# Node-ordered edges with a segmented running maximum, bf16 look-ups in the attention sums, and a 16-bit edge ordering, in a four-layer graph network

### What is the reference?

```python
h = (x_flat @ W_gat).reshape(M, HEADS, NUM_EXPERTS)      # 4 heads of 4
a_src = (h * att_src).sum(-1)
a_dst = (h * att_dst).sum(-1)
e = jax.nn.leaky_relu(a_src[src] + a_dst[dst], negative_slope=0.2)
e_max = jax.ops.segment_max(e, dst, num_segments=M)
ee = jnp.exp(e - e_max[dst])
denom = jax.ops.segment_sum(ee, dst, num_segments=M)
alpha = ee / (denom[dst] + 1e-16)
msg = h[src] * alpha[:, :, None]
agg = jax.ops.segment_sum(msg, dst, num_segments=M).reshape(M, HEADS * NUM_EXPERTS) + b_gat
...
agg = jax.ops.segment_sum(msg[edge_src], edge_dst, num_segments=x.shape[0])   # layer one
```

### What does the change do?

Layer one's `NodeOrder` takes the node number (times 128) and the place in the tile apart, so that each fits bf16. ScalarE makes the diagonals and compares by Sign, TensorE spreads two bf16 terms and adds the signs up by a product with ones, and VectorE is left with one comparison and the copy. In layer two `gat_edges` is rewritten: it orders the attention's edges by the same steps, gathers in that order, turns keys and scores, runs a segmented maximum by a scan along the edges of 20 tiles times five words, turns it back, and picks each node's last edge by a product. Its loop is written out in full. `gat_sums` casts the 0/1 matrix to bf16 on ScalarE, turns that, and looks up the node's scores as three bf16 parts, which VectorE adds; its 0/1 matrix for five tiles is made by one instruction.

```diff
 # sum_edges, ScalarE
-            run_slots(act, Q, NB, [(0, number)] + ([(2, scale)] if weighted else []))
+            run_slots(act, Q, NB, [(0, number)] + ([(2, scale)] if weighted else [])
+                      + ([] if beside is None else beside.scalar_phases(act)))
...
 # NodeOrder
+    def scalar_phases(self, act):
...
+            for k in range(K):
+                ins = nc.scalar.activation(self.diag[:, j % 2, k, :], self.ident_b[:], ACT.Copy, scale=self.high[:, bass.ds(q * K + k, 1)])
+            ins.then_inc(self.diag_made, 1)
...
+            for k in range(K):
+                ins = nc.scalar.activation(self.sign[:, j % 2, k, :], self.own_p[:, j % 2, k * 128:(k + 1) * 128], ACT.Sign,
+                                           bias=self.less_own[:, bass.ds(q * K + k, 1)])
+            ins.then_inc(self.signs_made, 1)
+        return [(4, make_diag), (5, compare)]
...
-            nc.tensor.matmul(self.own_p[:, j % 2, :], self.core.ones[:], self.diag[:, j % 2, :, :].rearrange("p k e -> p (k e)"),
-                             start=True, stop=True).then_inc(self.own_made, 1)
+            nc.tensor.matmul(self.own_p[:, j % 2, :], self.ones_b[:], self.diag[:, j % 2, :, :].rearrange("p k e -> p (k e)"),
+                             start=True, stop=False)
+            nc.tensor.matmul(self.own_p[:, j % 2, :], self.ones_b[0:1, :], self.own_row[:], start=False, stop=True).then_inc(self.own_made, 1)
+        def rank(q, j):
...
+            for k in range(K):
+                ins = nc.tensor.matmul(self.moved_p[:, j % 2, 256 + k:257 + k], self.sign[:, j % 2, k, :], self.ones_b[:, 0:1], start=True, stop=True)
+            ins.then_inc(self.ranks_made, 1)
...
-        return [(0, spread_own), (2, move)]
+        return [(1, spread_own), (2, rank), (3, move)]
...
-            v.tensor_tensor(lower, self.own_p[:, j % 2, :].rearrange("p (k e) -> p k e", k=K),
-                            self.own[:, bass.ds(q * K, K)].unsqueeze(2).broadcast_to(wide_k), ALU.is_lt)
-            dve.drain()
-            v.tensor_reduce(self.rank[:], lower, AX_X, ALU.add)
-            dve.drain()
...
-        return [(0, make_diag), (3, keep), (1, order)]
+        return [(4, keep), (3, order)]
...
+def run_static(count, phases):
+    for i in range(count + max(lag for lag, _ in phases)):
+        for lag, phase in phases:
+            if 0 <= i - lag < count:
+                phase(i - lag)
...
 # gat_edges, new; ordering as in NodeOrder
+    K, S = 4, 5
+    Q, NS, TS = ET_GAT // K, ET_GAT // (K * S), K * S
...
+            for t in range(ET_GAT):
+                if t % K == 0:
+                    pool.wait_ge(kept, t // K + 1)
+                if t % TS == 0 and t >= R * TS:
+                    pool.wait_ge(collected, t // TS - R + 1)
+                nc.gpsimd.indirect_dma_start(
+                    out=gathered_rows[:, t, 0:20], out_offset=None, in_=table,
+                    in_offset=bass.IndirectOffsetOnAxis(ap=index[:, t:t + 1].bitcast(U32), axis=0)).then_inc(gathered[t // TS % R], 16)
...
+            run_static(Q, [(9, ends_set(move_keys)), (0, make_diag), (1, compare), (8, ends_set(collect)), (10, ends_set(move_back))])
...
+                for k in range(K):
+                    ins = nc.tensor.matmul(out_p[0:TP, b % 2, 5 * k:5 * k + 5], pick[:, b % 2, k, :], back_s[:, b // S % 2, b % S * K + k, :],
+                                           start=True, stop=True)
+                ins.then_inc(out_made, 1)
+            run_static(Q, [(9, ends_set(turn)), (0, spread_own), (1, rank), (2, move), (10, ends_set(turn_back)), (16, choose)])
...
+                v.tensor_tensor(mine[:, 1:128], keys[:, 1:128], keys[:, 0:127], ALU.not_equal)
+                dve.drain()
+                v.tensor_scalar(step[:], mine[:, 0:128], -FAR, None, ALU.mult)
+                dve.drain()
+                first = (s % 2) * 256 + 128
+                v.tensor_tensor_scan(scanned[:, s % 2, :], step[:], turned_p[0:5 * TS, first:first + 128], -FAR, ALU.add, ALU.max)
+                dve.drain()
+                v.tensor_tensor(scanned[:, s % 2, :], scanned[:, s % 2, :], mine[:, 1:129], ALU.mult).then_inc(scanned_done, 1)
...
+                for k in range(K):
+                    mine = best[:, bass.ds(groups[k], 1), :]
+                    v.scalar_tensor_tensor(mine, out[:, k:k + 1, 0:4], absent[:, k:k + 1], mine, ALU.add, ALU.max)
+                    last_drain = dve.drain()
+                last_drain.then_inc(taken, 1)
+            run_static(Q, [(9, ends_set(scan)), (2, order), (3, keep), (4, ends_set(widen)), (15, mark), (17, take)])
...
 # gat_edges before: what is gone
-                for k in range(K):
-                    v.tensor_tensor(score[:, j % 2, k, :, :], other[:, k:k + 1, :].broadcast_to([128, 4, TP]),
-                                    rows[:, j, k, 16:20].unsqueeze(2).broadcast_to([128, 4, TP]), ALU.add)
...
-                v.tensor_reduce(top[:], turned_p[0:TP, :, :, :], AX_X, ALU.max)
...
 # gat_sums
-                    ins = nc.tensor.transpose(turned_p[0:TP, j % 2, k * 128:(k + 1) * 128], pick[:, j, k, :], core.ident[:])
+                    ins = nc.tensor.transpose(turned_p[0:TP, j % 2, k * 128:(k + 1) * 128], pick_b[:, j % 2, k, :], ident_b[:])
...
-                    ins = nc.tensor.matmul(node_p[:, j % 2, k * 8:(k + 1) * 8], pick_t[:, j % 2, k, :], node_scores[:, bass.ds(groups[k], 1), :],
+                    ins = nc.tensor.matmul(node_p[:, j % 2, k * 24:(k + 1) * 24], pick_t[:, j % 2, k, :], node_parts[:, bass.ds(groups[k], 1), :],
...
+                nc.scalar.copy(pick_b[:, j % 2, :, :], pick[:, j, :, :]).then_inc(cast, 1)
...
-                for k in range(K):
-                    v.tensor_scalar(pick[:, j, k, :], core.col[:, 0:TP], records[:, bass.ds(q * K + k, 1), 1], None, ALU.is_equal)
-                dve.drain().then_inc(picked, 1)
+                v.tensor_tensor(pick[:, j, :, :], core.col[:, 0:TP].unsqueeze(1).broadcast_to([128, K, TP]),
+                                records[:, bass.ds(q * K, K), 1:2].broadcast_to([128, K, TP]), ALU.is_equal).then_inc(picked, 1)
...
+                v.tensor_reduce(node[:], node_p[:, j % 2, 0:24 * K].rearrange("p (k s i) -> p k s i", k=K, i=3), AX_X, ALU.add)
+                dve.drain()
```

More of the change, by code:

```diff
@@ new lines, in scalar_phases, with make_diag, compare @@
+    def scalar_phases(self, act):
+        nc, K = self.core.nc, self.K
+        def make_diag(q, j):
+            if isinstance(q, int) and q == 0:
+                act.wait_ge(self.ready, 1)
+            reuse(act, self.own_made, q, j, 2, self.unroll)
+            for k in range(K):
+                ins = nc.scalar.activation(self.diag[:, j % 2, k, :], self.ident_b[:], ACT.Copy, scale=self.high[:, bass.ds(q * K + k, 1)])
+            ins.then_inc(self.diag_made, 1)
+        def compare(q, j):
+            act.wait_ge(self.own_made, q + 1)
+            reuse(act, self.ranks_made, q, j, 2, self.unroll)
+            for k in range(K):
[3 more added lines that the diff above has]
+        return [(4, make_diag), (5, compare)]
@@ new lines, in vector_phases @@
+        v.tensor_scalar(self.less_own, self.records[:, 0:ET_MAIN, 1], -128.0, self.core.row[:, 0:1], ALU.mult, ALU.subtract)
+        v.tensor_scalar(self.pair[:, :, 0], self.records[:, 0:ET_MAIN, 0], -HALF_N, None, ALU.add)
+        v.tensor_copy(self.pair[:, :, 1], self.records[:, 0:ET_MAIN, 1])
+        v.tensor_copy(self.ident_b[:], self.core.ident[:])
+        v.memset(self.ones_b[:], 1.0)
+        v.tensor_copy(self.own_row[:].rearrange("p (k e) -> p k e", k=K), self.core.col[0:1, :].unsqueeze(1).broadcast_to([1, K, 128]))
@@ L1686, in order @@
+        v.tensor_scalar(self.twice_col[:], self.core.col[:], 2.0, -127.0, ALU.mult, ALU.add)
+        v.memset(self.shift[:, :, 0], HALF_N)
+        v.memset(self.shift[:, :, 1], 0.0)
+        dve.drain().then_inc(self.ready, 1)
+        def order(q, j):
+            dve.wait_ge(self.ranks_made, q + 1)
             reuse(dve, self.moved, q, j, 2, self.unroll)
-            v.tensor_tensor(self.perm[:, j % 2, :, :], self.core.col[:].unsqueeze(1).broadcast_to(wide_k),
-                            self.rank[:].unsqueeze(2).broadcast_to(wide_k), ALU.is_equal)
@@ L1911, in _ @@
             dve.drain().then_inc(done, 1)
+def run_static(count, phases):
[3 more added lines that the diff above has]
+                phase(i - lag)
 def gat_edges(core, name, table, records, edge_group, gathered_rows, best):
     nc = core.nc
[L1918 to L1947, removed]
-                for k in range(K):
[L1949 to L1973, removed]
-                for k in range(K):
[L1975 to L1994, removed]
-                    v.tensor_tensor(score[:, j % 2, k, :, :], other[:, k:k + 1, :].broadcast_to([128, 4, TP]),
-                                    rows[:, j, k, 16:20].unsqueeze(2).broadcast_to([128, 4, TP]), ALU.add)
[L1997 to L2001, removed]
```

(180 more changed lines are left out.)

87 lines of the change are left out of this document (51 added, 36 removed).

### Where does the old version spend its time?

One profiled execution on the slowest core, in us unless ns is written; L12 is line 12 of the kernel. 1 busy time (PEld: TensorE's weight loads), 2 busy tenths in 40 slices (PEclk: granted clock), 3 DMA queues, 4 the chain that ended last, 5 costly groups with the idle time before them and its releaser, 6 DMA issues. The chain is left out here.

```text
span 9630.7 us, 116377 instructions
## 1 busy us (share of the span) xinstructions
PE 5618.2 (58%) x23243; PEld 4037.5 (42%) x23244; DVE 5051.2 (52%) x13202; ACT 1713.1 (18%) x5158; POOL 4336.0 (45%) x4372
## 2 busy tenths in 40 slices
PE   2735776366777665886663346583545555455644
PEld 1114224364555433775563345472333333333343
DVE  8944665426665325776426653424545545455442
ACT  1012553230001212443220000030000000000121
POOL 4647662135552343661434310044757747577013
PEclk6968898686777757997876655596767777677777
DMA  0011331222221121221000000023333423333012
GB/s 11 4 37 25 91 89 34 67 74 85 66 66 31 50 70 59 84 85 27 11 18 5 4 2 0 0 77 97 105 96 105 103 75 105 96 105 103 21 47 89
DMA packets 318762, 557.66 MB, mean 58 GB/s; under 512 B 111730, under 2 KB 206452, under 8 KB 318196
## 3 DMA queue, kind: packets, MB, share of 16 engines
q0 software_dynamic: 190848, 444.00, 17.7%
q1 hardware_dynamic: 127732, 111.69, 3.6%
HBM read 483.88 MB, written 69.69 MB: 57 GB/s over the span
## 5 line engine op out<-in xcount | busy, mean ns | idle before, releaser
L495 PE MATMUL l_edges_psum<-l_edges_rows,l_edges_pick 128*125 128x256 f32 (+1 forms) x4160 | 1527.1, 531 | 1107.4 <-issue 682.3
L495 PEld LDWEIGHTS l_edges_psum<-l_edges_rows,l_edges_pick 128*125 128x125 f32 x4160 | 1039.1, 262 | 1544.8 <-issue 1128.2
L521 DVE TENSOR_TENSOR l_conv_sums<-l_conv_sums,l_edges_psum 125x257 f32 (+1 forms) x1664 | 702.1, 422 | 917.6 <-issue 508.6
L459 POOL DMA_INDIRECT l_edges_rows<-l_rows,l_edges_index x832 | 815.1, 980 | 664.5 <-ACT l_edges_index L471 224.4
L459 POOL DMA_INDIRECT l_edges_rows<-l_table_edges,l_edges_index x832 | 789.2, 949 | 354.6 <-issue 244.9
L521 DVE TENSOR_TENSOR l_sums<-l_sums,l_edges_psum 125x512 f32 (+1 forms) x832 | 460.0, 553 | 395.0 <-issue 281.4
L198 POOL DMA_INDIRECT src_groups_record_slots<-src_groups_rec_s,src_groups_slot_s x400 | 518.8, 1297 | 231.6 <-issue 116.6
L1752 POOL DMA_INDIRECT l_edges_rows<-l_messages,l_edges_index x416 | 415.1, 998 | 333.9 <-ACT l_edges_index L1764 215.8
L495 PE MATMUL l_edges_psum<-l_edges_scaled,l_edges_pick 128*125 128x512 f32 x832 | 435.3, 679 | 192.6 <-DVE l_edges_pick L511 171.7
L1976 PE MATMUL l2f_edges_turned_p<-ident,l2f_edges_score 128*125 128x128 f32 x1120 | 239.7, 404 | 457.1 <-DVEq L2007 425.9
L459 POOL DMA_INDIRECT l_edges_rows<-l_table_nodes,l_edges_index x416 | 394.7, 949 | 244.5 <-issue 123.3
(11 more groups left out here) (892 smaller groups left out, 11592.8 us busy)
## 6 DMA issues: line engine op xcount, KB each, us to landing
l_edges_rows<-l_rows,l_edges_index POOLq DMA_INDIRECT x832, 2.7
l_edges_rows<-l_table_edges,l_edges_index POOLq DMA_INDIRECT x832, 2.8
l0f_e_w<-in_L_ffn_W SPq DMA_DIRECT2D x16, 512.0 KB, 9.9
l_edges_rows<-l_messages,l_edges_index POOLq DMA_INDIRECT x416, 2.8
l_edges_rows<-l_table_nodes,l_edges_index POOLq DMA_INDIRECT x416
l_edges_rows<-l_table_mid,l_edges_index POOLq DMA_INDIRECT x416, 2.8
src_groups_record_slots<-src_groups_rec_s,src_groups_slot_s POOLq DMA_INDIRECT x400, 2.6
l_rows<-l_norm_out_s SPq DMA_DIRECT2D x50, 125.0 KB
```

The source lines that it names most:

```text
L459: nc.gpsimd.indirect_dma_start(out=rows[:, j, k, 0:D], out_offset=None, in_=table, in_offset=bass.IndirectOffsetOnAxis(ap=index[:, j, k:k ...
L495: ins = nc.tensor.matmul(psum[0:TP, j % NP, k, 0:W], pick[:, j % 4, k, :], source, start=True, stop=True)
L521: v.tensor_tensor(total, total, psum[0:TP, j % NP, k, 0:W].unsqueeze(1), ALU.add)
```

### How fast was the old version?

| | us |
|---|---|
| median of three runs | 9634.39 (9632.0 to 9635.46) |
| the profiled execution, its own time | 9632.58 |
| its span in the profile | 9630.7 |
| VectorE busy / TensorE busy, whole span | 5051.2 / 5618.2 |
| layer one: ordering matrices made, first to last start | 2232.0 to 3033.8 |
| attention's scores spread (`gat_edges`), first to last start | 5032.0 to 5691.1 |
| granted TensorE clock, 2225 to 3040 / 5024 to 5695 / 5695 to 6230, of 1 | 0.72 / 0.62 / 0.50 |

### What was predicted before the run?

Three consecutive stages were to shorten: layer one to its cost alone, `gat_edges` by relieving VectorE, `gat_sums` from TensorE-bound to VectorE-bound. Savings of 170, 230 and 160 us sum to 560, taken as 530: 9100 us, between 9000 and 9200.

### Did it help?

Run time went down by 6.4%.

The changed kernel takes 9021.8 us (median of four runs, 9019.5 to 9022.3) against 9634.0 us before. The ratio is 0.9364, with a 95% interval of 0.9348 to 0.9380: 612 us, or 6.4%, are gone. The profiled execution's span is 9020.2 us.

A forecast was written before the change was run, and what follows sets the result against it.

The forecast's parts named there:

- All three savings: Three stages run one behind the other, so savings add up: layer one 170 us, `gat_edges` 230 us, `gat_sums` 160 us.
- The 30 us taken off the sum for hand-offs: Whole kernel: the sum of 560 us is taken as 530, since hand-offs between four engines seldom overlap as planned.
- three VectorE instructions of 0.69 us per batch, 214 us: Layer one's ordering: the change takes these off VectorE, 214 us of 104 batches.
- TensorE's passes: Layer one's ordering: the change halves or better these passes; no time was given for it.
- to what it costs alone, 640 us: Layer one: the stage falls from about 810 us to the loop without ordering, 395 us busy plus 245 us idle.
- the bound named for afterwards: `gat_edges`: VectorE's new work takes an estimated 5 to 6 us for each of 70 batches; gathers would take 350 us.
- Fill and tail: `gat_edges`: estimated at 40 us, within the 440 us forecast for the stage.
- The rival that would have made it slower: `gat_edges`: batches run one hand-off after the other, 13 us times 70, 910 us; whole 9870 us; slower 0.03.
- TensorE's short 16-bit passes: `gat_sums`: the transpose and two look-up passes shrink to short 16-bit ones; the two adding passes stay.
- the bound, TensorE before and VectorE at 6.5 us after: `gat_sums`: TensorE at half clock binds before, about 525 us; then VectorE, 6.5 us for each of 56 batches, 365 us.

### Why was the prediction right in the whole, and which of its steps failed?

The prediction was 9100 us, between 9000 and 9200; 9021.8 us were measured. Its direction held, and in two of the three stages so did its reason for what was slow before. All three savings were mis-sized: 170, 230 and 160 us were forecast for layer one, `gat_edges` and `gat_sums`, and 270, 283 and 60 were measured. That the sum came close is in part luck, since the 100 us too few in layer one and the 100 us too many in `gat_sums` cancel each other. The 30 us taken off the sum for hand-offs moved it away from the result.

**The main cause.** Two stages whose pace VectorE's work had set became stages that GpSimd's gathers set. Layer one's stage with the ordering gave 270 us and `gat_edges` gave 283 us of the 612; `gat_sums` gave the other 60. In both, GpSimd now issues a gather every 1.25 us with almost no break: 416 of them are 520 us of layer one's stage, and 280 are 350 us of `gat_edges`. The Trainium skill's page "Perfetto Trace Analysis", section "What 'DMA-bound' means", names as one kind of DMA-bound kernel that in which the issuing engine's sequencer track is solid DMA slices. The trace agrees but for the short gaps: 119 of GpSimd's 127 idle us in layer one are the 0.3 us between one gather and the next.

**Layer one: right cause, half of it missing.** The prediction took three VectorE instructions of 0.69 us per batch, 214 us, to be what held the stage, and named TensorE's passes beside them without a price. When those three instructions were put back into the changed kernel as work that nobody waits for, it took 9277.7 us, 256 us more. But when instead all of the ordering's matrices were made 32-bit again, with VectorE relieved, it took 9292.7 us, 271 us more: TensorE was then busy in all of a stretch of 505 us inside the stage, since the change gives it two products per batch that the kernel before did not have. Both parts are needed. Waits at hand-offs were not the main cause: spreading the old ordering over one more batch made its stage 47 us longer.

**Layer one: the size.** The step that failed was that the stage would fall "to what it costs alone, 640 us". That 640 was the busy time of the same loop without ordering, 395 us, plus all idle time ahead of its gathers, 245 us. Of this only 123 us are the gaps between gathers; 118 us are a single wait before the loop's first gather, which belongs to the stage ahead of it. The tile's own instructions show the true length (first and last start in us, in the changed kernel):

```profile
L459 POOL DMA_INDIRECT l_edges_rows<-l_table_nodes,l_edges_index x416: 942/946/1029, 5999.3 to 6519.4; - x139
```

From 5999.3 to 6519.4 us are 520 us, not 640, and the kernel before took as long for it (6610.5 to 7130.7 us). With that, the saving would have been put at 290 us, and 270 were measured.

**`gat_edges`: right, a little under-sized.** The forecast was 670 us falling to 440, a saving of 230; measured were 283. VectorE, with 328 us of spreading and reducing scores, was indeed what held the stage: the old stage did not move when half of TensorE's transposes were left out (661.5 against 659.1 us), and it fell by 166 us when VectorE loaded no group numbers. The step that failed is the bound named for afterwards, VectorE at 5 to 6 us per batch. The 5 us of gathers per batch of four tiles set the pace instead: VectorE was busy for 199 of the stage's 412 us and waited for other engines for 127 us. Fill and tail cost 60 us, not 40. The rival that would have made it slower, batches that run one hand-off after the other at 13 us each, did not come about.

**`gat_sums`: over-sized.** The forecast was 525 us falling to 365 by VectorE at 6.5 us per batch, a saving of 160; measured were 60, at 7.7 us per batch from the first to the last 0/1 matrix. TensorE's short 16-bit passes came as expected. The step that failed was the bound, TensorE before and VectorE at 6.5 us after: in every second batch TensorE and VectorE each stop for 4 to 5 us, at the same time, to load ten group numbers. The kernel before had these stops already, as its groups by line show (5010 to 6100 us; the stage ends at 6224):

```profile
L2057 PE MATMUL l2f_sums_node_p<-l2f_gat_node,l2f_sums_pick_t 125*128 x430 | 95.5, 355 | 89.8 <-issue 89.8
...
L2119 DVE TENSOR_TENSOR l2f_gat_sums<-l2f_gat_sums,l2f_sums_out_p 125x20 f32 x200 | 35.0, 175 | 127.9 <-issue 127.9
```

Over the whole stage TensorE was busy for only 317 of 514 us then. Its stop ahead of the look-ups was 117 us before and is 138 us now, VectorE's ahead of the additions, short gaps included, 179 and 180 us: the change left both. With constants in place of the loads the whole changed kernel took 8878.2 us, 144 us less, and a batch took 5.2 us. The Trainium skill's page "DMA: Bandwidth & Descriptors", section "Latency and other measured facts", gives a floor of about 0.6 us for one `tensor_load`; no run here shows one load by itself. A stop of 4.2 us on VectorE and 4.9 us on TensorE stands ahead of the first use of ten numbers.

**What stays open.** That VectorE alone was full in layer one before is inferred: its instructions put back restore most of the stage's length, and slack at the hand-offs does not shorten it, but no run took only them away. VectorE was busy for 548 of 815 us there. Of its stops the trace puts 99 us down to TensorE's products:

```profile
L521 DVE TENSOR_TENSOR l_sums<-l_sums,l_edges_psum 125x256 f32 x416 | 174.6, 420 | 194.0 <-PE l_edges_psum L495 98.7 <-issue 95.4
```

They are at most 3.0 us long and stand where VectorE also loads eight group numbers per two batches, so which of the two ended them is not settled. How much of layer one's old batch of 7.7 us went into these loads was not measured by itself, and the new stops of 2 to 3 us in the spread-out ordering are not explained. Nor has VectorE much room left in layer one after the change: only 45 of 530 us of its time are waits put down to another engine.

### What carries over to other kernels?

Count an engine as full by its busy time, its gaps between small instructions and its loads of run-time addresses together; two engines that load the same numbers can stop together, which shows as idle time marked "issue" and not as busy time. Work moved off a full engine must fit where it goes: here the move paid only with 16-bit passes on TensorE, and of the 278 us by which layer one's ordering became shorter, each half without the other kept 34 us at most. To find what a stage costs alone, take its first and last start, since the idle time ahead of a group also holds the wait before the stage began.

### What was not expected of the hardware?

Ten group numbers that are used as addresses cost TensorE and VectorE a stop of 4 to 5 us per two batches in `gat_sums`: without them the stage of 28 such pairs was 137 us shorter, the gaps between instructions with such addresses included. In `gat_edges` before, they were 166 of 659 us, about as much as all of VectorE's spreading of scores (170 us).
